# Expert rows written by token and choice instead of added, in a mixture-of-experts layer on eight cores

## What was changed

Each token has two rows now in `z_rows` and in `parts`, number 2 * token + choice; `z16` is stored twice for it, and both halves of `parts` are cleared. A slot without a token gets a row number at or above 1296, which is out of bounds: the indirect write, and the gathers from tile 5 on, skip such rows. The gathers from tile 5 on use the same row numbers as the writes. The writes store and don't accumulate, and wait for no earlier write. The residual stays in SBUF, and VectorE adds it at the end. Tiles 0 to 15 are written, and the last two are kept and put to their tokens by TensorE. The order of tokens in `result` goes from (p r) to (r p), so each row is a stretch of 768 B in HBM.

```diff
@@ -66,7 +66,7 @@
     NT = NE + ND
-    KEPT = 3
+    KEPT = 2
     ADDED = NT - KEPT
...
@@ -156,7 +156,7 @@
         upto = sb("upto", [128, NE, NE])
-        token_id = sb("token_id", [P, ST])
+        first_row = sb("first_row", [P, ST])
         pad_row = sb("pad_row", [128, 1])
...
@@ -349,13 +349,17 @@
         token_of = later_1.take("token_of", [128, NT])
+        token_of_i = later_1.take("token_of_i", [128, NT], u32)
         to_token = [later_1.take(f"to_token{i}", [128, ROWS, P], fp16) for i in range(KEPT)]
         bias_rows = nc.dram_tensor("bias_rows", [2, NE, HID + D], fp16, kind="Internal").ap()
-        z_rows = nc.dram_tensor("z_rows", [S * L, 4 * DA], fp16, kind="Internal").ap()
-        other_out = nc.dram_tensor("other_out", [S * L + PAD_ROWS, D], fp32, kind="Internal").ap()
+        z_rows = nc.dram_tensor("z_rows", [TOP * S * L, 4 * DA], fp16, kind="Internal").ap()
+        parts = nc.dram_tensor("parts", [2 * 6 * 128, D], fp32, kind="Internal").ap()
+        assert 2 * 6 * 128 >= TOP * S * L + PAD_ROWS
+        of_choice = parts[0:TOP * S * L, :].rearrange("(r p c) d -> c p r d", p=P, c=TOP)
+        by_token = out[0:S * L, :].rearrange("(r p) d -> p r d", p=P)
...
@@ -616,11 +620,10 @@
-                rows = lambda b: b[s.n * L:(s.n + 1) * L, :].rearrange("(t p) d -> p t d", t=T)
-                sp.wait_ge(s.hx_saved, 4)
-                sp.dma_start(rows(out), s.hx[:, :, :]).then_inc(s.rows_stored, 16)
                 sp.wait_ge(s.z16_ready, 1)
-                sp.dma_start(rows(z_rows), s.z16[:, :, :]).then_inc(s.rows_stored, 16)
+                mine = z_rows[TOP * s.n * L:TOP * (s.n + 1) * L, :].rearrange("(t p c) d -> c p t d", p=P, c=TOP)
+                for c in range(TOP):
+                    sp.dma_start(mine[c], s.z16[:, :, :]).then_inc(s.rows_stored, 16)
...
@@ -655,20 +658,21 @@
             load_biases(sp, 0)
-            sp.dma_start(other_out[0:6 * 128, :].rearrange("(p r) d -> p (r d)", p=128), no_rows[:, :])\
-                .then_inc(cleared, 16)
+            for half in range(2):
+                sp.dma_start(parts[6 * 128 * half:6 * 128 * (half + 1), :].rearrange("(p r) d -> p (r d)", p=128), no_rows[:, :])\
+                    .then_inc(cleared, 16)
             for m in range(NSLOT, len(all_pieces)):
                 store_rows(s)
-            by_partition = lambda b: b[0:S * L, :].rearrange("(p r) d -> p r d", p=P)
-            for a in (ADDED % 2, 1 - ADDED % 2):
-                sp.wait_ge(added[a], 16 * ((ADDED + 1 - a) // 2))
-                sp.dma_start((result, other_part)[a][:, :, :], by_partition((out, other_out)[a])).then_inc(result_loaded[a], 16)
+            for a in range(NYG):
+                sp.wait_ge(written[a], 16 * ((ADDED + NYG - 1 - a) // NYG))
+            for c in range(TOP):
+                sp.dma_start((result, other_part)[c][:, :, :], of_choice[c]).then_inc(result_loaded[c], 16)
             for k in (0, 2):
                 r = slice(2 * k, 2 * k + 2)
-                sp.dma_start(by_partition(out)[:, r, :], result[:, r, :]).then_inc(stored[k], 16)
+                sp.dma_start(by_token[:, r, :], result[:, r, :]).then_inc(stored[k], 16)
             for k in range(3):
...
@@ -747,13 +751,12 @@
             note(iota(further_ramp[:, :], [[1, ND]], 0, 0))
-            note(iota(pad_row[:, :], [[1, 1]], S * L, 1))
-            step(iota(token_id[:, :], [[P, ST]], 0, 1))
+            note(iota(pad_row[:, :], [[1, 1]], TOP * S * L, 1))
+            note(iota(first_row[:, :], [[TOP * P, ST]], 0, TOP))
             step(pool.memset(upto[:, :, :], 1.0))
             note(pool.memset(tokc[:, :, 1, :], 1.0))
-            step(pool.tensor_copy(tokc[:, :, 0, :], token_id[:, :, None].to_broadcast((P, ST, NT))))
             assert steps[0] == NSETUP, steps[0]
...
@@ -826,34 +829,38 @@
             def gather(i):
-                pool.wait_ge(row_in_ready, i)
+                if i <= NXG:
+                    pool.wait_ge(row_in_ready, i)
+                else:
+                    pool.wait_ge(rows_ready, i + 1)
                 if i > NXG:
                     pool.wait_ge(gT_full, i - NXG + 1)
-                pool.indirect_dma_start(out=xg[i % NXG][:, :], out_offset=None, in_=z_rows, in_offset=rows_of(row_in, i))\
-                    .then_inc(gathered[i % NXG], 16)
-
-            def add(i):
+                if i <= NXG:
+                    pool.indirect_dma_start(out=xg[i % NXG][:, :], out_offset=None, in_=z_rows, in_offset=rows_of(row_in, i))\
+                        .then_inc(gathered[i % NXG], 16)
+                else:
+                    pool.indirect_dma_start(out=xg[i % NXG][:, :], out_offset=None, in_=z_rows, in_offset=rows_of(row_out, i),
+                                            bounds_check=TOP * S * L - 1, oob_is_err=False).then_inc(gathered[i % NXG], 16)
+
+            def write(i):
                 pool.wait_ge(rows_ready, i + 1)
                 pool.wait_ge(y_read, i + 1)
-
-                if i >= 2:
-                    pool.wait_ge(added[i % 2], 16 * (i // 2))
-                pool.indirect_dma_start(out=(out, other_out)[i % 2], out_offset=rows_of(row_out, i), in_=yg[i % NYG][:, :], in_offset=None,
-                                        compute_op=ALU.add).then_inc(added[i % 2], 16)
+                pool.indirect_dma_start(out=parts, out_offset=rows_of(row_out, i), in_=yg[i % NYG][:, :], in_offset=None,
+                                        bounds_check=TOP * S * L - 1, oob_is_err=False).then_inc(written[i % NYG], 16)
                 pool.wait_ge(s.rows_stored, 32)
-            pool.wait_ge(cleared, 16)
+            pool.wait_ge(cleared, 32)
             for i in range(1, NXG + 1):
                 if i == 2:
-                    pool.iota(token_ramp[:, :, :], pattern=[[1, ROWS], [ROWS, P]], base=0, channel_multiplier=0,
+                    pool.iota(token_ramp[:, :, :], pattern=[[P, ROWS], [1, P]], base=0, channel_multiplier=0,
                               allow_small_or_imprecise_dtypes=True).then_inc(ramp_ready, 1)
                 if i < ADDED:
-                    add(i)
+                    write(i)
...
@@ -1474,7 +1481,7 @@
                     j = i - NYG
-                    act.wait_ge(added[j % 2], 16 * (j // 2 + 1))
+                    act.wait_ge(written[j % NYG], 16 * (j // NYG + 1))
                 A(yg[i % NYG][:, :], y_banks[i % 2][:, 0:D], ACT.Copy, scale=weight[:, i:i + 1]).then_inc(y_read, 1)
...
@@ -1489,7 +1496,7 @@
             act.wait_ge(result_ready, 2)
-            act.dma_start(out[0:S * L, :].rearrange("(p r) d -> p r d", p=P)[:, 2:4, :], result[:, 2:4, :]).then_inc(stored[1], 16)
+            act.dma_start(by_token[:, 2:4, :], result[:, 2:4, :]).then_inc(stored[1], 16)
...
@@ -1695,6 +1702,7 @@
                 V.tensor_tensor(taken[:, mine, :], chosen[:, 0, mine, :], chosen[:, 1, mine, :], ALU.add).then_inc(taken_ready, 1)
+                V.tensor_tensor(tokc[:, mine, 0, 0:NE], chosen[:, 1, mine, :], first_row[:, mine, None].to_broadcast((P, T, NE)), ALU.add)
                 for m in range(TOP):
...
@@ -1748,16 +1756,18 @@
                 m = meta_bank[:, 0:4 * NT].rearrange("p (i m) -> p i m", m=4)[:, c, :]
-                if tiles[0]:
+                if tiles[0] and tiles[0] <= NXG:
                     V.tensor_copy(row_in[:, c], m[:, :, 0]).then_inc(row_in_ready, n)
                 link(V.tensor_tensor(row_out_f[:, c], m[:, :, 0], row_out_f[:, c], ALU.subtract))
+                V.tensor_tensor(row_out[:, c], row_out_f[:, c], pad_row[:, :].to_broadcast((128, n)), ALU.add).then_inc(rows_ready, n)
                 if tiles[-1] >= ADDED:
-                    first = max(tiles[0], ADDED)
-                    link(V.tensor_tensor(token_of[:, first:c.stop], row_out_f[:, first:c.stop], pad_row[:, :].to_broadcast((128, c.stop - first)), ALU.add))
-                V.tensor_tensor(row_out[:, c], row_out_f[:, c], pad_row[:, :].to_broadcast((128, n)), ALU.add).then_inc(rows_ready, n)
+                    kept = slice(max(tiles[0], ADDED), c.stop)
+                    dve.wait_ge(rows_ready, tiles[-1] + 1)
+                    link(V.tensor_scalar(token_of_i[:, kept], row_out[:, kept], 1, None, ALU.logical_shift_right))
+                    link(V.tensor_copy(token_of[:, kept], token_of_i[:, kept]))
...
@@ -1786,10 +1796,10 @@
                 link(V.tensor_tensor(rel[:, :, NE:NT], rel[:, :, NE:NT], base[0:P, None, :].to_broadcast((P, ST, ND)), ALU.subtract))
-                for part in (2, 3):
+                for part in (2, 3, 0):
                     yield
                     link(V.tensor_tensor(by_expert[:, :, :, :], tokc[:, :, part, None, 0:NE].to_broadcast((P, ST, ND, NE)), mine, ALU.mult))
-                    with nc.allow_low_precision(reason="one term of each sum at most isn't zero"):
+                    with nc.allow_low_precision(reason="one term of each sum at most isn't zero, rows are whole numbers below 2048"):
```

(13 more changed lines are left out.)

## The computation

```python
# h: the tokens after attention, [16, 324, 192]; one core has 648 tokens
xt = layernorm(h).reshape(-1, 192)
gate = xt @ Wg + bg                                   # 8 experts
scores, idx = top_k(gate, 2)
y_e = gelu(xt @ W1[e] + b1[e]) @ W2[e] + b2[e]        # hidden width 768, for each expert e
out = sum(scores[:, c] * y_{idx[:, c]} for c in (0, 1))
return h + out
```

## Where the time went without the edit

| | us |
|---|---|
| time, median of 3 runs | 285.9 (282.44 to 287.87) |
| the profiled execution | 286.51 |
| its span, slowest core (core 6) | 284.8 |
| spans of the eight cores | 276.0 to 284.8 |
| granted TensorE clock, mean of each core | 0.944 to 0.963 |

### Its profile

The page is one execution under the profiler, slowest core; times in us unless marked ns, Lnnn a source line. Parts: engine busy times, 40 slices in busy tenths (PEclk is TensorE's granted clock), DMA queues, the critical chain, the costliest instruction groups (busy, mean ns, idle before and its releaser), DMA issues.

```text
span 284.8 us, 8096 instructions; the slowest of 8 cores (276.0 to 284.8 us)
## 1 busy us (share of the span) xinstructions
PE 223.6 (79%) x3207; PEld 179.8 (63%) x3207; DVE 202.6 (71%) x513; ACT 136.3 (48%) x270; POOL 101.8 (36%) x140
## 2 busy tenths in 40 slices
PE   0058649998998979959897897867879794997994
PEld 0034426775686666647666776636779693996983
DVE  1286996727948934797998988787999576385644
ACT  2004235647044072544577777433747573475740
POOL 6795251337000025010201120103547788378410
PEclk9999977999999997997999999787999999699999
DMA  6769907084010200155245535421123532345452
GB/s 149 221 152 232 237 15 198 5 205 160 2 58 2 87 2 0 46 160 171 78 118 177 152 85 153 123 85 37 40 39 50 75 50 31 54 40 61 51 156 70
DMA packets 19117, 27.27 MB, mean 96 GB/s; under 512 B 2274, under 2 KB 13802, under 8 KB 19080
## 3 DMA queue, kind: packets, MB, share of 16 engines
q1 hardware_dynamic: 15684, 22.58, 29.1%
q0 software_dynamic: 2976, 3.70, 9.6%
q10 hardware_dynamic: 420, 0.47, 0.7%
HBM read 23.00 MB, written 3.75 MB: 94 GB/s over the span
## 4 chain that ended last, share of the span: by engine, by line
PE 45%; DVE 28%; DMA 13%; ACT 5%; issue 4%; POOL 3%; SPq 1%; DVEq 0%; POOLq 0%; ACTq 0%
DMA xg<-z_rows,row_in 7%; PE banks L1261 6%; PE banks L1286 6%; DMA xin<-in_x_dram 5%; PE banks L1103 4%; DVE wexps L1663 4%; DVE pooled L1579 3%; PE banks L1071 3%; PE banks L1114 2%; PE banks L911 2%; PE banks L869 2%; PE banks L1123 2%; ACT prob L1415 2%; PE banks L1094 2%; DVE select L1714 2%
## 5 line engine op out<-in xcount | busy, mean ns | idle before, releaser
L762 POOL TENSOR_TENSOR rstd<-spread,mhalf 108x3 f32<-108x3 f32 x8 | 8.4, 1045 | 62.9 <-DVE spread L1530 58.7
L1807 DVE TENSOR_TENSOR he<-he,he 128x384 f16<-128x384 f32 x36 | 19.2, 553 | 16.2 <-ACT he L1466 16.1
L1286 PE MATMUL banks<-wexps,he 128*128 (+1 forms) x324 | 30.6, 249 | 0.0
L832 POOL DMA_INDIRECT xg<-z_rows,row_in x17 | 22.8, 1343 | 21.5 <-DVE row_in L1741 9.2
L1349 ACT ACTIVATE wexps<-stage 128x768 f16<-128x768 f32 (+1 forms) x32 | 23.4, 759 | 10.0 <-DMA stage<-in_L_ffn_W_dram 7.2
L1286 PEld LDWEIGHTS banks<-wexps,he 128*128 128x128 f16 x324 | 27.3, 99 | 0.7
L1663 DVE TENSOR_TENSOR wexps<-stage,wexps 128x576 f16<-128x576 f32 (+2 forms) x32 | 26.7, 850 | 0.4 <-ACT wexps L1349 0.2
L937 PE MATMUL banks<-cwrep,prob 112*108 112x192 f32 (+1 forms) x24 | 8.2, 485 | 23.0 <-DMA cwrep<-tok_channel_weights_dram 15.3
L1579 DVE TENSOR_REDUCE pooled<-xin 112x14 f32<-112x896 f32 x12 | 13.0, 1084 | 12.4 <-DMA xin<-in_x_dram 12.2
L1465 ACT ACTIVATE he<-banks 128x384 f32<-128x384 f32 x36 | 17.7, 491 | 7.1 <-PE banks L1261 6.3
L937 PEld LDWEIGHTS banks<-cwrep,prob 112*108 112x108 f32 (+1 forms) x24 | 5.1, 237 | 25.1 <-DMA cwrep<-tok_channel_weights_dram 15.3
(11 more groups left out here) (269 smaller groups left out, 563.3 us busy)
## 6 DMA issues: line engine op xcount, KB each, us to landing
xin<-in_x_dram SPq DMA_DIRECT2D x12, 392.0 KB, 11.9
stage<-in_L_ffn_W_dram SPq DMA_DIRECT2D x16, 288.0 KB, 3.0
stage<-in_L_ffn_W_dram SPq DMA_DIRECT2D x8, 384.0 KB, 3.3
stage<-in_L_ffn_W_dram SPq DMA_DIRECT2D x16, 192.0 KB, 3.5
z_rows<-z SPq DMA_DIRECT2D x2, 324.0 KB
wm_in<-in_L_attn_mlp_w_dram SPq DMA_DIRECT2D x1, 576.0 KB, 6.6
other_out<-no_rows SPq DMA_DIRECT2D x1, 576.0 KB, 6.4
out_dram<-hx SPq DMA_DIRECT2D x2, 243.0 KB
```

The source lines that it names most:

```text
L832: pool.indirect_dma_start(out=xg[i % NXG][:, :], out_offset=None, in_=z_rows, in_offset=rows_of(row_in, i))\
L1286: ins = mm(o, he16[i % NHB][:, a, j // 3, j % 3, :], w[:, b, j * D:(j + 1) * D], start=False, stop=(j == NJ - 1 and m == 2))
L1807: V.tensor_tensor(he16[i % NHB][:, 1, half], he[i % NHB][:, half], he16[i % NHB][:, 0, half], ALU.subtract)\
```

## On the chip

Run time went up by 2.5%.

The changed kernel takes 291.8 us, the median of 4 runs (291.40 to 301.37), and the kernel before 285.6 us in the runs beside them. The ratio is 1.025, with a 95% interval of 1.014 to 1.036: slower, and whether by more than 2% the interval leaves open. A run that was disturbed is left out of the ratio. The profiled execution took 291.55 us, and its slowest core, core 1, has a span of 289.8 us; the others lie between 279.0 and 289.4 us.

What follows compares the result with a forecast made beforehand. The prediction took TensorE to set the pace of the expert stage, delayed by late gathers. From 285.9 us it took 10 us off, added 4.5 for the longer end and 0.5 ahead of the stage: 281 us, range 275.5 to 287.5.

Steps and rivals of the forecast that it cites:

- the end gets longer, by 4.5 us: Kernel's end: one tile more to write, later loads and two residual sums put its end 4.5 us behind TensorE's old end.
- One tile less for TensorE to put to its tokens: End of the kernel: TensorE's smaller part there was forecast to give nothing back.
- the small rows of the loads: Loads at the end: reading 768 B rows instead of one stretch per partition, listed within the 4.5 us, without its own size.
- 7 to 8 of the 9.9 us back, and the 2.2 us of clock: about 10 us: Expert stage: TensorE's waits for gathered rows shrink by 7 to 8 us and half-clock loss by 2.2, about 10 us together.
- the clock's 2.2 us: Expert stage: about 2.2 us lost to half-clock matmuls behind the longest gather, with the second layer beside it, forecast to return.
- the order of GpSimd's issues: Expert stage: gathers are late because GpSimd issues gathers and additions in order, each addition awaiting the one two tiles before.
- the 8.65 us gather: Expert stage: the longest of the late gathers, behind which matmuls took 3.20 us where the next tile takes 1.70.
- The half microsecond: Doubled store of rows, doubled clearing and small VectorE steps ahead of the expert stage add about half a microsecond.
- The rival named in the prediction: Expert stage: gathers stay late through GpSimd's time and row traffic, leaving the longer end, 290 us; no chance of its own.

## Review

### Why the forecast of 281 us was wrong

**The main cause.** The end of the kernel became longer by 5 to 6 us, and the stage ahead of it gained nothing on the cores that set the time. The slowest cores show it: tile 15's weighted result was done at 272.5 us before and at 272.3 us after the change, and from there to the end of the span it took 12.3 us before and 17.5 us after. With one tile more kept in SBUF and one fewer written than in the changed kernel, and nothing else altered, TensorE's end was followed by 2.4 us of waits and sums in place of 7.0, and the ratio was 1.0105, where the changed kernel has 1.025 and variants beside this run 1.019 to 1.023.

**Right: the end gets longer, by 4.5 us.** The forecast had the last write near 273.5 us, the loads landed at 281.5 and the residual's sums done at 284.5. Core 1 has 273.1, 281.8 and 284.9. Behind tile 15's result the growth is 5.1 us in the median. Part of the agreement is luck. The forecast had the loads issued 3.5 us behind the start of the last write and landed 4.5 us later; they were issued after 2.5 us (4.5 behind the last addition before the change), and took 6.2. It also took 280.0 us for TensorE's end before the change, from a row that lacked some matmuls; the end was at 280.7. One tile less for TensorE to put to its tokens gave nothing back at the end, as forecast: TensorE's part is 1.0 us shorter, and it isn't what the end waits for.

**Wrong in its reason: the small rows of the loads.** The forecast listed rows of 768 B among the causes of the longer end. With rows of 4,608 B in place of 768 B the sums began 6.6 us after the first load, against 6.3. The two loads of 486 KB start together and move 972 KB; before the change one of them was issued 4.4 us ahead of the other. That this is the reason is likely, and not shown.

**The step that failed: "7 to 8 of the 9.9 us back, and the 2.2 us of clock: about 10 us".** TensorE waited 9.9 us for gathered rows before the change, and ran at the half clock behind the longest of these waits. The forecast gave all of it one cause, that GpSimd's additions wait for one another, and took that cause away. The runs showed other causes: with plain writes that wait for no other write, but every row gathered again from tile 9 on, tiles 5 to 15 took 42.8 us on the better half of the chip and 44.0 on the other, about what they took before (43.1 and 44.4). And the clock's 2.2 us didn't come back either: on the slowest core the matmuls behind a gather of 7.85 us took 3.20 us again.
- In the middle, tiles 5 to 15, the gain came: 8.0 us on cores 4 to 7, where every interval fell to 3.5 to 3.9 us, TensorE's own pace. But it came from the gathers that skip the rows of empty slots, not from plain writes. With every row gathered again the better half of the chip took 42.8 us in place of 36.4, most of it behind one GpSimd instruction of 5.2 us, while writes that accumulate took it only to 38.9.
- On the other four cores, 0 to 3, the middle gave back 1.1 us, and the worse half of one kernel against the worse half of the other 2.4 us (44.4 to 42.0). There GpSimd's DMA instructions of 4 to 6 us remained. Over all the kernels run, most end about 0.9 us after an unbroken chain of VectorE's operations, and with that chain shortened by about 1 us a tile the worse half went from 42.0 to 38.3 us. So they hang on what VectorE does beside them; but the same chain also let a gather through in 1.21 us on another core, so what decides between the two is not shown. The forecast took the order of GpSimd's issues for the reason, and left out that inside the 8.65 us gather that it named GpSimd's own instruction took 5.01 us in the kernel before, on core 6:

```profile
233.58 5.01 POOL L832 DMA_INDIRECT xg<-z_rows,row_in  x1 [0.30 <-issue]
```

- From tile 0's to tile 5's result 3.8 us were lost that the sum didn't have. The gathers from tile 5 on wait for row numbers that VectorE writes later. TensorE's wait for tile 5's rows became 2.00 us where it was 1.61 on the same core, and behind it the matmuls ran at the half clock for a while: the granted clock was 0.82 on average from 208 to 216 us, 1.00 before. Gathering tiles 5 to 7 by the first row numbers again, with three tiles kept, removed this fall and moved it to the next wait; only 0.8 us came back, so the rest of the loss isn't accounted for.

So for the half that set the time the stage's terms were +3.8 and -2.4 us, 1.4 us more in place of 10 less. The half microsecond that the forecast put ahead of the stage came as forecast: tile 0's result is at 201.0 us, and was at 200.5.

**The rival named in the prediction** was that the gathers stay late because of GpSimd's time and the row traffic, which would leave the longer end and 290 us. That is near what happened on four of the eight cores, and the time of the kernel, 291.8 us, is that of its slowest core. The forecast gave it a small chance, since it looked for one cause on all cores.

**Left open:** what decides whether a GpSimd instruction beside such a chain takes 1.2 us or 6.2; why one half of the chip keeps the long instructions and the other doesn't (which half it is differs between the kernels), and how the 1.9 us between them come about that the shorter chain left.

### What to carry to other kernels

Before a last step moves from additions in order to "write all, read all, sum", count what then follows the last write: its landing, all loads at once, and every sum; here 13.3 us from the start of the last write to the end of the last sum on the slowest core, of which TensorE's work on the kept tiles covers only the first 6.3. When a wait is to shrink, look at what each of its occurrences hangs on, and at waits that grow a little: on one core here 0.4 us more was followed by matmuls 1 us longer, at the half clock. Where gathers and scatters issued by GpSimd lie beside long unbroken runs of VectorE, look at how long GpSimd's own instruction takes.

### What the runs showed of the hardware

- Indirect writes of tiles of 128 slots take GpSimd 1.02 us plain and 1.59 us accumulating (medians), and accumulating took its queue from 1,584 packets to 3,120. Skipping the rows of empty slots saves neither: a gather takes GpSimd 0.98 us with every row and at least 1.02 us with the empty ones skipped, at 1,584 packets both ways. What is saved is bytes, 2.29 MB on its queue in place of 3.04.
- Some of GpSimd's DMA instructions grew to 3.6 to 6.2 us beside unbroken VectorE work: on seven cores of the kernel before, five of the changed kernel, and some in every variant. On the other cores of these two kernels none took 3 us, with the same VectorE work beside them.
- Two loads of 486 KB that start together landed about 6 us after the first was issued, whether in rows of 768 or 4,608 B.
- A wait of TensorE of 1.61 us was followed by the full clock and one of 2.00 us by the half, on the same core at the same place of the program. Waits of 1.2 to 1.4 us at this place were followed by the full clock too, and so was one of 2.08 us on another core.
